# Decoder layer on one core: weights a pair earlier, one power ahead of the normalisation, the first table in the attention's close, and high-part matmuls with their own wait

**Profile.** One profiled execution on the slowest core, in us unless ns is written; L12 is line 12 of the kernel. 1 busy time (PEld: TensorE's weight loads), 2 busy tenths in 40 slices (PEclk: granted clock), 3 DMA queues, 4 the chain that ended last, 5 costly groups with the idle time before them and its releaser, 6 DMA issues. The chain is left out here.

```text
span 1675.7 us, 31882 instructions
## 1 busy us (share of the span) xinstructions
PE 1605.6 (96%) x12212; PEld 1150.9 (69%) x12212; DVE 1186.5 (71%) x1831; ACT 1150.9 (69%) x1518; POOL 710.3 (42%) x668
## 2 busy tenths in 40 slices
PE   6999999999999999999999999998789999999995
PEld 5756776676676667567667766754467887888884
DVE  5577668667756766875776586798577777777774
ACT  5697778778677867867777796678145656665664
POOL 2033105303411520340241044246268878897886
PEclk8999999999999999999999999999799999999998
DMA  5100202200210220120022022001612222222211
GB/s 168 52 26 1 77 1 77 76 2 11 86 57 1 77 77 1 45 89 20 1 77 76 2 77 76 27 26 51 160 33 82 76 83 82 81 75 82 76 41 61
DMA packets 49183, 95.88 MB, mean 57 GB/s; under 512 B 3552, under 2 KB 3872, under 8 KB 49056
## 3 DMA queue, kind: packets, MB, share of 16 engines
q1 hardware_dynamic: 38944, 76.29, 14.5%
q10 hardware_dynamic: 10112, 17.69, 2.9%
HBM read 60.38 MB, written 33.59 MB: 56 GB/s over the span
## 5 line engine op out<-in xcount | busy, mean ns | idle before, releaser
L762 DVE SCALAR_TENSOR_TENSOR feat<-feat,phases 128x1024 f32<-128x1024 f32 x256 | 300.9, 1216 | 196.1 <-ACT feat L655 195.9
L655 ACT ACTIVATE feat<-phases 128x1024 f32<-128x1024 f32 x256 | 248.3, 1023 | 141.6 <-PE phases L508 120.0
L662 ACT ACTIVATE feat<-feat 128x1024 f32<-128x1024 f32 x256 | 271.7, 1062 | 66.2 <-DVE feat L762 57.4
L380 POOL TENSOR_TENSOR xt_hi<-xt_raw,zero 128x512 fp32r<-128x512 f32 x60 | 68.5, 1172 | 537.8 <-PE bank L499 507.5
L668 ACT ACTIVATE feat<-feat 128x1024 f32<-128x1024 f32 x256 | 255.6, 1047 | 2.5 <-DVE feat L769 2.5
L769 DVE TENSOR_SCALAR feat<-feat 128x1024 int32<-128x1024 int32 x256 | 196.9, 773 | 47.1 <-ACT feat L662 46.8
L393 POOL TENSOR_TENSOR res<-res,bo_all 128x512 f32<-128x512 f32 x60 | 72.2, 1229 | 183.7 <-DMA res<-x 183.4
L596 PE MATMUL kv_sum<-feat,kv_cols 128*32 128x512 f32 x1024 | 124.3, 603 | 0.0
L570 PE MATMUL kv_sum<-feat,v 128*32 128x256 f32 x2048 | 123.8, 382 | 0.0
L1222 ACT ACTIVATE xs<-xs,shift,rstd 128x512 f32<-128x512 f32 x96 | 71.4, 806 | 67.9 <-POOL shift L1097 67.9
L497 PE MATMUL bank<-xt_hi,win_hi 128*128 128x512 f32 x256 | 108.7, 424 | 8.2 <-DVE win_lo L711 8.2
(11 more groups left out here) (209 smaller groups left out, 3951.8 us busy)
## 6 DMA issues: line engine op xcount, KB each, us to landing
normed<-res SPq DMA_DIRECT2D x32, 513.0 KB, 4.3
xt_raw<-xT SPq DMA_DIRECT2D x15, 1024.0 KB, 7.0
res<-x SPq DMA_DIRECT2D x30, 512.0 KB, 4.3
xs<-normed SPq DMA_DIRECT2D x24, 513.0 KB, 3.8
out<-xs ACTq DMA_DIRECT2D x24, 512.0 KB, 2.8
feat<-normed SPq DMA_DIRECT2D x8, 513.0 KB, 3.8
out<-feat ACTq DMA_DIRECT2D x8, 512.0 KB, 2.8
xt_raw<-ctx SPq DMA_DIRECT2D x8, 256.0 KB, 3.6
```

The lines of the kernel that those rows point to most:

```text
L655: act.activation(feat[2 * (w % 2) + p][:, 0, :], phases[:, 2 * p:2 * p + 2, :].rearrange("p h n -> p (h n)"), ACT.Identity, bias=ROUND).th ...
L662: act.activation(f[:, 1, :], f[:, 0, :], ACT.Sin, scale=-TWO_PI).then_inc(sin_done, 1)
L762: dve.scalar_tensor_tensor(f[:, 0, :], f[:, 0, :], ROUND, phases[:, 2 * p:2 * p + 2, :].rearrange("p h n -> p (h n)"), ALU.subtract, ALU.s ...
```

**Old kernel.**

| what | us |
|---|---|
| median of 3 runs | 1680.27 (1674.74 to 1681.06) |
| the profiled execution, its own time | 1677.48 |
| its span | 1675.7 |
| PE busy | 1605.6 (96%) |
| DVE busy | 1186.5 (71%) |
| ACT busy | 1150.9 (69%) |
| POOL busy | 710.3 (42%) |

**Task.**

```python
x = layernorm(x + attention(x))      # q, k, v, o: 512x512; features cos, sin of a 128-wide projection per head
h = rmsnorm(x, g_res) @ W_in.T + b_in
h_patch = rmsnorm(ctx, g_init)[..., :512]        # 64 patches per batch
h = scan(h_patch)[patch_of_each_token] + h       # a decayed sum over patches, one row per token
x = layernorm(x + h)
x = layernorm(x + mx_quantize(x) @ mx_quantize(Wf).T + bias)
```

**Patch.** Seven edits. (1) `Wf` is rounded from pair 2 on instead of pair 3, and `WinT` is scaled and split in the last batch, right behind, instead of in the tail. (2) The two reciprocal roots in series, 1/sqrt(var + eps) and 1/sqrt(var*rstd^2 + eps), become one power of var*(1 + eps) + eps*eps, whose argument VectorE makes; the normalisation waits for that power alone, the store for the remaining four steps. (3) The first batch's context table is made in the attention's tail (steps "context", "table", "parts") instead of in the second half's slot 0, into the buffer `kept.fold`. (4) Slot 0 of the second half loses "patch" and "table" and both turns come ahead of the choice. (5) The load of the next context waits for one patch fewer. (6) In lin and ffn the eight matmuls with the high part come first and wait for ScalarE's high part; the four with the low part wait for VectorE's low part. (7) Semaphore counts follow.

```diff
         15: [... norm(0, 0), norm(0, 1), ("ends",), W(1, 0),
-             ("repeats",), W(1, 1), W(1, 2), W(1, 3), stats(1), norm(1, 0), norm(1, 1)],
+             ("repeats",), W(1, 1), ("context",), W(1, 2), W(1, 3), stats(1), ("table",), norm(1, 0), norm(1, 1), ("parts",)],
...
-        LN_STEPS = 8
+        LN_STEPS = 5
             def store(k, last=False):
+                sp.wait_ge(ln_step, LN_STEPS * (k + 1))
...
             def powers(k, last=False):
-                pool.wait_ge(moments_done, k + 1)
-                step(1, pool.tensor_tensor(shifted, var, eps[:, 0, :], ALU.add))
-                step(2, pool.tensor_tensor(rstd, shifted, half_power[:, 0, :], ALU.pow))
-                step(3, pool.tensor_tensor(vr, var, rstd, ALU.mult))
-                step(4, pool.tensor_tensor(square, vr, rstd, ALU.mult))
-                step(5, pool.tensor_tensor(shifted, square, eps[:, 1, :], ALU.add))
-                step(6, pool.tensor_tensor(inv, shifted, half_power[:, 0, :], ALU.pow))
-                step(7, pool.tensor_tensor(scale, rstd, inv, ALU.mult))
+                pool.wait_ge(var_ready, k + 1)
+                pool.tensor_tensor(scale, spread_var, half_power[:, 0, :], ALU.pow).then_inc(ln_step, 1)
+                pool.tensor_tensor(shifted, var, eps[:, 0, :], ALU.add).then_inc(ln_step, 1)
+                pool.tensor_tensor(root, spread_var, half_power[:, 1, :], ALU.pow).then_inc(ln_step, 1)
+                pool.wait_ge(ln_step, base + 3)
+                pool.tensor_tensor(rstd, shifted, half_power[:, 0, :], ALU.pow).then_inc(ln_step, 1)
+                pool.wait_ge(ln_step, base + 4)
...
-                pool.tensor_tensor(res[:, :, RMS_COL:RMS_COL + 1]..., shifted, half_power[:, 1, :], ALU.pow)
+                pool.tensor_tensor(res[:, :, RMS_COL:RMS_COL + 1]..., root, rstd, ALU.mult)
...
                 if mode == "tail":
                     add_last_bias()
-                    residual_weight(i - 1)
                     powers(2 * i - 2)
+                    pool.wait_ge(squared, 1)
+                    pool.tensor_tensor(shifted_square[:], mean_square[:], rms_eps[:], ALU.add).then_inc(context_scaled, 1)
+                    pool.wait_ge(context_scaled, 1)
+                    pool.tensor_tensor(context_inv[:], shifted_square[:], minus_half, ALU.pow).then_inc(context_scaled, 1)
                     powers(2 * i - 1, last=True)
...
                     quantise_weight()
+                    residual_weight(i)
...
+                    elif kind == "table":                                    # TensorE, attention's tail
+                        pe.wait_ge(patch_ready, 1)
+                        pe.wait_ge(ends_step, 1)
+                        pe.matmul(out_part[0], kept.decay[:], patch, start=True, stop=True).then_inc(table_done, 1)
...
+                    elif kind == "context":                                  # ScalarE
+                        act.wait_ge(kept.context_in, 16)
+                        act.wait_ge(win_split, KD)
+                        act.activation(squares, context, ACT.Square, scale=DCTX ** -0.5, accum_out=mean_square[:]).then_inc(squared, 1)
+                    elif kind == "parts":
+                        act.wait_ge(table_read, 1)
+                        act.activation(table_parts, table, ACT.Identity).then_inc(table_hi, 1)
...
-                    if mode == "last" and s == ("cos", 3):                   # VectorE
+                    if mode == "last" and s == ("cos", 2):
                         weight_peaks()
-                    elif mode == "last" and s == ("cos", 4):
+                    elif mode == "last" and s == ("cos", 3):
                         weight_steps(0)
-                    elif mode == "last" and s[0] == "cos" and 5 <= s[1] <= 8:
+                    elif mode == "last" and s[0] == "cos" and 4 <= s[1] <= 7:
...
                         last.then_inc(moments_done, 1)
+                        dve.wait_ge(moments_done, k + 1)
+                        dve.tensor_scalar(ln[:, 0, :], moments[:, :, 1], 1.0 + RMS_EPS, LN_EPS * RMS_EPS, ALU.mult, ALU.add).then_inc(var_ready, 1)
                     elif kind == "norm":
-                        dve.wait_ge(ln_step, LN_STEPS * (k + 1))
+                        dve.wait_ge(ln_step, LN_STEPS * k + 1)
...
+                    elif kind == "context":
+                        dve.wait_ge(context_scaled, 2)
+                        dve.wait_ge(constants_in, 16 * 3)
+                        dve.scalar_tensor_tensor(patch, context[:, 0:D], context_inv[:], kv_cols[0:PATCHES, 1, :], ALU.mult, ALU.mult).then_inc(patch_ready, 1)
+                    elif kind == "table":
+                        dve.wait_ge(table_done, 1)
+                        dve.tensor_tensor(table, out_part[0], kv_cols[:, 0, :], ALU.add).then_inc(table_read, 1)
+                    elif kind == "parts":
+                        dve.wait_ge(table_hi, 1)
+                        dve.tensor_tensor(table_parts[low, :], table[low, :], table_parts[low, :].bitcast(F32), ALU.subtract)
...
-            [("select",), ("turn", 0), ("patch",), ("count",), ("table",), ("choose",), ("turn", 1), ("means",), ("norms",)],
+            [("select",), ("turn", 0), ("count",), ("turn", 1), ("choose",), ("means",), ("norms",)],
...
-                        sp.wait_ge(patch_ready, b)
+                        wait(sp, patch_ready, b - 1)
...
                     elif kind == "lin":
-                        freed(last_use, place(mode, ("turn", k, t)))
-                        product(b[:], turn_hi[t], turn_lo[t], win_hi, win_lo, False)
+                        freed(last_use)
+                        wait(pe, hi_ready, i * hi_order.n + hi_place(mode, ("turn", k, t)) + 1)
+                        high_product(b[:], turn_hi[t], win_hi, win_lo)
+                        freed(place(mode, ("turn", k, t)))
+                        low_product(b[:], turn_lo[t], win_hi, False)
...
                     elif kind == "ffn":
-                        freed(last_use, place(mode, ("back", k, t)))
-                        product(b[:], back_hi[t], back_lo[t], wf_hi, wf_lo, True).then_inc(product_done, 1)
+                        freed(last_use)
+                        wait(pe, hi_ready, i * hi_order.n + hi_place(mode, ("back", k, t)) + 1)
+                        high_product(b[:], back_hi[t], wf_hi, wf_lo)
+                        freed(place(mode, ("back", k, t)))
+                        low_product(b[:], back_lo[t], wf_hi, True).then_inc(product_done, 1)
```

More of the change, by code:

```diff
@@ L253, in attention @@
         win_in, win_scaled, win_hi_done, win_split = sem("win_in"), sem("win_scaled"), sem("win_hi_done"), sem("win_split")
+        context = kept.xt_raw[0:PATCHES, 0:2, :].rearrange("p a n -> p (a n)")
+        squares = win_stage[0:PATCHES, 0:2, :].rearrange("p a n -> p (a n)")
+        patch, table = kept.xt_raw[0:PATCHES, 2, :], kept.xt_raw[:, 3, :]
+        table_parts = kept.fold[:, 0:D].bitcast(F32R)
+        mean_square, shifted_square, context_inv = sb("first_mean_square", [PATCHES, 1]), sb("first_shifted_square", [PATCHES, 1]), sb("context_inv", [PATCHES, 1])
+        rms_eps, minus_half = sb("context_eps", [PATCHES, 1]), half_power[0:PATCHES, 0, 0:1]
+        squared, context_scaled, patch_ready, table_done, table_read = (sem("squared"), sem("context_scaled"), sem("context_patch"),
+                                                                       sem("context_table"), sem("context_read"))
+        table_hi = sem("context_hi")
         x_last_in, wf_hi_done = sem("x_last_in"), sem("wf_hi_done")
@@ L398, in powers @@
                 var = moments[:, :, 1]
-                shifted, rstd, vr, square, inv, scale = (ln[:, n, :] for n in range(6))
+                spread_var, scale, shifted, rstd, root = (ln[:, n, :] for n in (0, 5, 1, 2, 3))
                 base = k * LN_STEPS
-                def step(n, instruction):
-                    instruction.then_inc(ln_step, 1)
-                    pool.wait_ge(ln_step, base + n)
-                pool.wait_ge(moments_done, k + 1)
-                step(1, pool.tensor_tensor(shifted, var, eps[:, 0, :], ALU.add))
-                step(2, pool.tensor_tensor(rstd, shifted, half_power[:, 0, :], ALU.pow))
-                step(3, pool.tensor_tensor(vr, var, rstd, ALU.mult))
-                step(4, pool.tensor_tensor(square, vr, rstd, ALU.mult))
-                step(5, pool.tensor_tensor(shifted, square, eps[:, 1, :], ALU.add))
-                step(6, pool.tensor_tensor(inv, shifted, half_power[:, 0, :], ALU.pow))
-                step(7, pool.tensor_tensor(scale, rstd, inv, ALU.mult))
+                pool.wait_ge(var_ready, k + 1)
[5 more added lines that the diff above has]
+                pool.wait_ge(ln_step, base + 4)
                 if last:
@@ L744, in batch @@
                         low_parts(s[1])
-                    if mode == "last" and s == ("cos", 3):
+                    if mode == "last" and s == ("cos", 2):
```

(59 more changed lines are left out.)

5 lines of the change are left out of this document (2 added, 3 removed).

**Forecast.** The prediction took TensorE as the bound, busy 1605.6 of 1675.7 us, with gains only where it is not full. Terms 1.7 + 3.1 + 3 + 3 = 10.8 us gave about 1669.5 us, between 1662 and 1678.

**After the run.** New time over old: 0.9984, so close to no change.

| what | before | after |
|---|---|---|
| median, us (20 runs of each) | 1678.59 (1674.39 to 1681.21) | 1675.11 (1673.91 to 1677.10) |
| profiled execution, its own time | 1677.48 | 1674.77 |
| its span | 1675.7 | 1672.1 |

The ratio after to before is 0.9984 (95% interval 0.9976 to 0.9991): about 3 us faster. The forecast was 10.8 us. The time lies in the forecast's range; the change of "over 0.5%" that was held likeliest did not come. The forecast counted from 1680.27, a median of three runs, where the 20 runs give 1678.59; so its time of 1669.5 us is missed by 5.6 us, but its saving by 7.3 us (3.5 timed, 10.8 forecast).

A forecast was written before the change was run, and what follows sets the result against it.

The forecast's parts named there:

- over 0.5%: Whole kernel: faster by over 0.5%, chance 0.58, against 0.36 for within 0.5% and 0.06 for slower.
- the end of the first half: At the join: normalisation starts about 3.3 us sooner, the store still waits for the whole chain; block ends perhaps 1.7 us sooner.
- the opening of the second: Second half's start to first weight product: patch, table matmul and their wait gone, 3.3 us stay ahead; 3.1 us less.
- the split products: Second half: high part's matmuls skip the low part's wait, 0.7 us at five exposed waits plus some in the opening; 3 us.
- the weights: Last attention batch: rounding a pair sooner partly hides VectorE's blocking where TensorE has little stored work; 3 us, clock included.
- The strongest way to the other side: Last attention batch: GpSimd's 15 us of weight products slow VectorE, TensorE idles 15 us more; about 1687 us.

**Why the forecast of 10.8 us came out as 3.**

The forecast was a sum of four terms: the end of the first half (1.7 us), the opening of the second (3.1), the split products (3) and the weights (3). The first two were right to half a microsecond at the places they name, the weights won somewhat more, and the split products nothing; a cost that the sum had no term for took back half of it. So the time fell in the range with one main step of the prediction missing.

**The main cause: the table's move put the wait for a late load in front of the last evictions.** The step that scales the first context stands, in VectorE's order, before the evictions of the last two output tiles (the steps in which VectorE reads TensorE's finished products out of their banks). Its data, 256 KB of context, is issued at 1180.89 us, last on a queue that already holds a store and other loads of some 2.7 MB in all, and lands 8.3 us later. VectorE waits 7.66 us for it with the two tiles finished or about to finish on TensorE. The time from the first half's last matmul to the second half's first, the close, became 13.38 us, from 9.84 us before. With the context's load and that of `g_init` issued ahead of the others it is 7.82 us, and the kernel takes 0.9931 of the time before (1667.61 us) instead of 0.9984: the late loads cost 5.6 us in the close (6.7 to 6.8 us in two other kernels with the same order of loads). With the table left in the second half the close is 7.74 us and the kernel takes 0.9949 of the time before (1670.83 us). So as written the move of the table is a loss: the whole change without it is 0.35% better (5.9 us, uncertain by 3 us).

The Trainium skill, "DMA: Bandwidth & Descriptors", section "Queues, rings and completion order", says that on each DMA engine a queue's descriptors are consumed in ring order. The traces agree: the same load landed 3.7 us after its issue when it was issued first, and 8.3 us after it behind the others. They don't tell the order on the queue from the bandwidth that the other loads take.

**The block's end sooner by one power, 1.7 us: right in size.** From VectorE's last statistics to the second half's first matmul it takes 6.68 us instead of 8.68, that is 2.0 us less; with the eight steps put back it takes 8.79 us, and the kernel loses 0.16%, 2.7 us. The term also left out a second gain: in the last batch's earlier rows VectorE idles 1.29 us for the eight steps, TensorE waits 1.77 us behind it instead of 0.39, and its clock falls to 0.56 for 3 us instead of staying at 1.00; with the eight steps the last output matmul starts 3.2 us later than in the changed kernel. The step that failed is the one behind the term: "the block ends perhaps 1.7 us sooner" took the statistics' own start as untouched. It moved from 1192.03 to 1193.96, although TensorE had finished 3.6 us sooner. The prediction traced the chain from the variance on and not what now stands ahead of it in VectorE's order.

**The opening without patch and table, 3.1 us: right.** From the second half's first matmul to its first weight product it takes 2.99 us instead of 6.42, 3.4 us less.

**The high part's matmuls with their own wait, 3 us: nothing.** With the products joined again the kernel takes 0.9968 of the time before (1674.95 us), and 0.9984 (1675.11 us) with them split; from the first weight product to the end it is 468.6 and 468.5 us. So the split wins nothing, and may cost something. The wait itself did go: 5.3 us for low parts with joined products, none with split ones. But the split kernel waits 3.0 us for high parts, 1.5 us longer for GpSimd's scaled tile and 0.8 us longer for the next context's patch, 5.3 us in all. The term's own sum was loose: five waits of 0.7 us are 3.5 us, and two of the five are those of the opening, which were to come on top. The step that failed: a wait in the table of waits was counted as a loss that falls away with its cause. What a split product starts sooner, it waits for later, because the next releaser (ScalarE's high part, GpSimd's scale, VectorE's patch) is as late.

**The weights a pair earlier, 3 us: rather too small.** With this edit alone undone the kernel is 0.27% slower, 4.5 us (uncertain by 2 us), and its last output matmul starts at 1192.61 us instead of 1187.26; 0.7 us of that is there before the edit acts. The forecast saw one stretch, in which TensorE now is busy for 37.25 of 40 us instead of 35.83 at a clock of 0.96 instead of 0.91. It left out the stretch behind it: TensorE's two largest waits for VectorE between 1100 and 1180 us fall from 7.9 us to 3.6 us, half of that at the transposes of the weight (all its waits for VectorE there from 11.5 to 8.8 us).

**The strongest way to the other side, 1687 us, failed.** GpSimd does the weight's products in that stretch now (24.29 us busy instead of 13.85), and VectorE, which has 35.14 us of work in it instead of 33.88, doesn't make TensorE wait longer: between 1100 and 1180 us TensorE's waits for it are 8.8 us instead of 10.9 before.

**Two stalls that nobody had foreseen, 2.1 us.** VectorE's comparison for the next batch's last tokens takes 1.67 us (and 1.84 us at its next turn) instead of 0.73, and each time TensorE loses about 1.1 us of its lead. GpSimd's pair of bias additions starts 1.42 us ahead of the comparison in the changed kernel (1.25 us at the second place) and 1.16 us before (1.15 us). In the changed kernel the comparison ends only 0.5 us after GpSimd's pair does; before, GpSimd's pair takes 3.04 us instead of 2.55 and the comparison isn't held up. The stalls are gone only when the table is back in the second half; why its place shifts the two instructions by 0.1 to 0.26 us wasn't found.

The Trainium skill, "SBUF — State Buffer", section "Who interferes with whom", says that VectorE in a two-port mode, which a tensor_scalar can enter, and GpSimd share a pair of ports as a lock: whoever issues first holds it for its whole instruction. The trace agrees that one of the two is held up, VectorE by 0.9 us or GpSimd by 0.5 us; it doesn't show the port.

The sum by TensorE's starts in the two profiled executions: the first half is 1.6 us later at 960 us and 3.6 us sooner at its end, so weights and powers together win about 5.2 us between. The close is 3.5 us longer, 2.0 us won by the powers and 5.6 us lost to the late loads; the opening is 3.4 us shorter. From the first weight product to the end the time is the same to 0.1 us, with the two stalls in it. The spans differ by 3.6 us; 1678.59 - 1675.11 = 3.5 us were timed.

What makes up for the two stalls isn't shown. 1.8 us of it arises before the first product with `Wf`, which starts 37.6 us after the first weight product in the changed kernel and 39.4 us before; with the products joined it is 37.1 us, so the split isn't the cause. In the four other kernels with the same second half it is 37.8 to 39.1 us, so much of it can be the lower clock, which lasted longer in that stretch in the execution of the kernel before (0.50 and 0.52 from 1236 to 1242 us). Open is also why the first half is later at 960 us.

**What to carry to other kernels.**

When work is moved onto an engine ahead of the steps that close a block, write down for each of its inputs when the load is issued and what stands before it on its queue: on an engine that runs in order a late input delays everything behind it, and moving the load can be worth more than moving the work. Repair one such input and look again, since a second may be hidden behind it, as `g_init` was behind the context. And take a row of the table of waits as a saving only after asking which releaser comes next at the same place.

**What the runs showed of the hardware.**

The lower clock lasted for different times after the same wait. Some 28 to 31 us into the second half TensorE waits 3.2 us for the patch, and behind it the granted clock is low. In the changed kernel it is back at full within a few microseconds; in the kernel with only the context's load moved it takes twice as long. Windows of the two (us, busy PE, PEld, DVE, ACT, POOL, granted clock, DMA share, GB/s), the changed kernel first:

```profile
1233.00:1236.00 3.00, 3.00 (x13) 2.51 (x13) 2.64 (x4) 0.33 (x1) 2.97 (x3) 0.60 0.91 273
1236.00:1239.00 3.00, 3.00 (x15) 2.45 (x14) 2.63 (x6) 2.80 (x7) 0.02 (x1) 1.00 0.41 153
```

```profile
1228.00:1231.00 3.00, 3.00 (x12) 2.62 (x12) 2.30 (x4) 0.76 (x2) 2.53 (x3) 0.50 0.96 321
1231.00:1234.00 3.00, 3.00 (x11) 2.34 (x10) 2.94 (x7) 2.36 (x6) 0.38 (x2) 0.64 0.19 72
```

A clock of 0.50 is the lower of TensorE's two levels, 1.2 of 2.4 GHz, and 1.00 the upper. The lower lasted about 3.4 us in the first and about 7 us in the second. By this and its like at the drain, the time from the first weight product to the end is 468.5 to 469.0 us in some profiled executions and 471.4 to 471.6 us in others with the same second half, 3 us that no edit explains; single spans shouldn't be compared more finely than that. TensorE's starts in the first half scatter as well, by 0.3 to 2.7 us at 960 us.

How long a small load takes hung on what was ahead of it: the 256 KB of context took 3.7 us from issue to landing with nothing ahead of it in the close, and 8.3 us behind the store and the other loads.
